# Float8 rounding in the second expert stage: whole pieces between experts, or single steps between VectorE's splits

## The diff under test

The rounding function makes one of its six steps per call. Each of experts 1 to 6 gets one piece: steps 0 to 3 after the splits of chunks 3 to 6, steps 4 and 5 after the low part of the next expert's slots. The third weight is loaded in expert 3 instead of expert 6. VectorE's and SyncE's programs of this stage hold all eight experts one after the other, where a hardware loop ran experts 2 to 5.

```diff
-def round_to_float8(nc, own, src, step, dst):
+def round_to_float8(nc, own, k, src, step, dst):
...
-    own.link(nc.vector.tensor_scalar(step.bitcast(I32), src.bitcast(I32), 0x7F800000, None, ALU.bitwise_and))
-    own.link(nc.vector.tensor_scalar(step, step, least, 1.5 * 2.0 ** (23 - bits), ALU.max, ALU.mult))
-    own.link(nc.vector.tensor_tensor(src, src, step, ALU.add))
-    own.link(nc.vector.tensor_tensor(src, src, step, ALU.subtract))
-
-    own.link(nc.vector.tensor_scalar(step, src, beyond, 0.0, ALU.mult, ALU.mult))
-    return nc.vector.tensor_tensor(dst, src, step, ALU.add)
+    own.wait()
+    if k == 0:
+        own.mark(nc.vector.tensor_scalar(step.bitcast(I32), src.bitcast(I32), 0x7F800000, None, ALU.bitwise_and))
+    if k == 1:
+        own.mark(nc.vector.tensor_scalar(step, step, least, 1.5 * 2.0 ** (23 - bits), ALU.max, ALU.mult))
+    if k == 2:
+        own.mark(nc.vector.tensor_tensor(src, src, step, ALU.add))
+    if k == 3:
+        own.mark(nc.vector.tensor_tensor(src, src, step, ALU.subtract))
+    if k == 4:
+        own.mark(nc.vector.tensor_scalar(step, src, beyond, 0.0, ALU.mult, ALU.mult))
+    if k == 5:
+        return nc.vector.tensor_tensor(dst, src, step, ALU.add)
...
-            PIECES = [("gate", 0, 0), ("gate", 1, 1), ("up", 0, 1), ("up", 1, E - 2), ("down", 0, E - 2), ("down", 1, E - 1)]
+            PIECES = [("gate", 0), ("gate", 1), ("up", 0), ("up", 1), ("down", 0), ("down", 1)]
+            FIRST = 1
...
             def expert(e, g, j):                       # SyncE
-                if prepare and isinstance(e, int) and e == E - 2:
+                if prepare and e == FIRST + 2:
                     sp.wait_ge(r_done, 2)
...
                     nc.vector.tensor_tensor(h_l[:, c, :], hg[:, c, :], f32(h_h[:, c, :]),
                                             ALU.subtract).then_inc(s["h_split"], 1)
+                    if prepare and 3 <= c < 7:
+                        round_piece(e - FIRST, c - 3)
                 if not (isinstance(e, int) and e == E - 1):
                     slots_lo(e + 1)
-                if prepare and isinstance(e, int):
-                    for i, (_, _, at) in enumerate(PIECES):
-                        if at == e:
-                            round_piece(i)
+                if prepare:
+                    for k in (4, 5):
+                        round_piece(e - FIRST, k)
...
-            in_pairs(dve, E, expert)
+            if prepare:
+                for e in range(E):
+                    expert(e, e // 2, e % 2)
+            else:
+                in_pairs(dve, E, expert)
```

More of the change, by code:

```diff
@@ L253, in expert @@
                              ys[0:LASTW, 2, :]).then_inc(s["y_out"], 16)
-            in_pairs(sp, E, expert)
+            if prepare:
+                for e in range(E):
+                    expert(e, e // 2, e % 2)
+            else:
+                in_pairs(sp, E, expert)
             sp.wait_ge(s["y_out"], 32 * E)
@@ L432, in slots_lo, with round_piece @@
                 last.then_inc(s["xs_lo"], 1)
-            def round_piece(i):
-                n, part, _ = PIECES[i]
+            def round_piece(i, k):
+                if i not in range(len(PIECES)):
+                    return
+                n, part = PIECES[i]
                 src, dst = raw_weight(n), prepare[n][1]
@@ L438, in round_piece @@
                 step = spare[:, size["gate"] + size["up"]:][:, 0:size[n] // 2].rearrange("p (k c) -> p k c", k=half)
[L439 to L442, removed]
+                if k == 0:
+                    dve.wait_ge(r_in[n], 16)
+                    wait(dve, r_done, i)
+                at = slice(part * half, (part + 1) * half)
+                last = round_to_float8(nc, rounds, k, src[:, at, :], step, dst[:, at, :])
+                if k == 5:
+                    last.then_inc(r_done, 1)
             rounds = Chain(dve, s["round"])
```

## What the kernel has to compute

```python
x = x + 0.5 * L0_ffn(layernorm(x))     # 8 experts, top 1, capacity 320 slots each
x = x + L0_attn(layernorm(x))
x = x + 0.5 * L0_ffn(layernorm(x))     # the second expert stage
x = x + 0.5 * L1_ffn(layernorm(x))     # float8 weights
x = x + L1_attn(layernorm(x))
x = x + 0.5 * L1_ffn(layernorm(x))

# an expert:   h = gelu(slots @ wi, approximate=False);  out = h @ wo
# float8:      wq = w.astype(jnp.float8_e4m3fn).astype(x.dtype)      gate_w, up_w (256 x 768), down_w (768 x 256)
```

## The kernel as it stood

| | us |
|---|---|
| median of 3 runs | 1486.28 (1484.19 to 1489.39) |
| profiled execution | 1480.53, span 1478.8 |
| PE busy in the span | 1291.2 (87%) |
| DVE, ACT, POOL busy | 916.9, 705.8, 737.8 |
| granted TensorE clock, mean | 0.943 of full speed |

### One profiled run, no edit

How to read it: one execution, slowest core, us unless ns; L and a number is a source line. 1 busy time by engine, 2 the same in 40 slices (tenths; PEclk the granted TensorE clock), 3 DMA queues, 4 the chain that set the end, 5 groups by cost and what they waited for, 6 DMA issues and landing times. The chain is left out here.

```text
span 1478.8 us, 22897 instructions
## 1 busy us (share of the span) xinstructions
PE 1291.2 (87%) x7893; PEld 1004.8 (68%) x7902; DVE 916.9 (62%) x1801; ACT 705.8 (48%) x1610; POOL 737.8 (50%) x655
## 2 busy tenths in 40 slices
PE   5799938998998999985779938978999999999798
PEld 5699833443543443445779836758899999999677
DVE  6365658766666667636676867744656656555565
ACT  3355324545435535422335504437666666666543
POOL 5545444975855865445445525464533233324143
PEclk9999967999999999995889969989999999999999
DMA  7355130000000000004344312011000000000201
GB/s 282 117 165 189 39 100 1 0 1 1 0 1 1 1 1 1 1 0 171 128 149 150 105 48 96 1 57 58 29 1 2 1 0 0 0 1 1 69 15 44
DMA packets 51264, 74.95 MB, mean 51 GB/s; under 512 B 4032, under 2 KB 42080, under 8 KB 51168
## 3 DMA queue, kind: packets, MB, share of 16 engines
q1 hardware_dynamic: 48096, 65.30, 13.5%
q0 software_dynamic: 3072, 8.39, 1.8%
HBM read 57.17 MB, written 16.52 MB: 50 GB/s over the span
## 5 line engine op out<-in xcount | busy, mean ns | idle before, releaser
L855 POOL TENSOR_TENSOR gqa_PS<-gqa_PT 128x512 f32<-128x512 f32 x128 | 160.6, 1277 | 149.8 <-ACT gqa_PT L916 91.9
L959 DVE TENSOR_REDUCE gqa_M<-gqa_A_ps 128x2 f32<-128x1024 f32 x126 | 153.0, 1215 | 68.4 <-PE gqa_A_ps L1107 68.0
L916 ACT ACTIVATE gqa_PT<-gqa_ring 128x512 f32<-128x512 f32 x256 | 139.1, 601 | 90.0 <-PE gqa_ring L1115 83.4
L1402 POOL TENSOR_TENSOR win_E<-win_E,win_inverse 128x512 f32<-128x512 f32 x64 | 66.6, 1041 | 212.4 <-DVE win_inverse L1536 212.4
L285 POOL TENSOR_TENSOR moe_wi_l<-moe_wi_raw,moe_wi_h 128x2048 fp32r<-128x2048 f32 x16 | 74.3, 4642 | 124.3 <-ACT moe_wi_h L319 124.3
L1126 PE MATMUL gqa_V_ps<-gqa_PT,gqa_V 128*64 128x512 f32 x512 | 127.1, 617 | 6.2 <-DVE gqa_sumT L969 4.7
L1441 ACT ACTIVATE win_E<-win_S_ps,win_negmax 128x128 f32<-128x128 f32 x256 | 90.4, 365 | 83.7 <-DVE win_negmax L1532 83.7
L460 DVE CAST moe_h_h<-moe_hg 128x320 fp32r<-128x320 f32 x128 | 67.0, 524 | 79.1 <-ACT moe_hg L336 78.8
L1832 POOL TENSOR_TENSOR ffn_f_l<-ffn_f,ffn_f_h 128x512 fp32r<-128x512 f32 x48 | 62.3, 1300 | 83.3 <-ACT ffn_f_h L1855 83.3
L336 ACT ACTIVATE moe_hg<-moe_bank 128x320 f32<-128x320 f32 x128 | 56.0, 438 | 71.8 <-PE moe_bank L551 70.9
L562 PE MATMUL moe_bank<-moe_h_h,moe_wo_h 128*128 128x320 f32 x256 | 83.3, 326 | 6.9 <-DVE moe_h_l L461 6.9
(11 more groups left out here) (287 smaller groups left out, 3936.1 us busy)
## 6 DMA issues: line engine op xcount, KB each, us to landing
moe_wi_raw<-in_L_ffn_wi SPq DMA_DIRECT2D x16, 1024.0 KB, 5.7
moe_wo_raw<-in_L_ffn_wo SPq DMA_DIRECT2D x16, 1024.0 KB, 8.4
moe_xg<-slots SPq DMA_DIRECT2D x16, 256.0 KB, 7.7
expert_rows<-moe_ys SPq DMA_DIRECT2D x16, 256.0 KB, 2.2
slots<-moe_h_l SPq DMA_DIRECT2D x5, 512.0 KB, 8.6
all_X<-in_L_attn_x SPq DMA_DIRECT2D x4, 512.0 KB, 5.8
win_raw<-in_L_attn_Wo SPq DMA_DIRECT2D x8, 256.0 KB, 2.8
out<-all_X SPq DMA_DIRECT2D x3, 512.0 KB, 3.6
```

The lines of the kernel that those rows point to most:

```text
L855: nc.gpsimd.tensor_tensor(PS[:, i, f, :], PT[:, f, 2 * i, :], PT[:, f, 2 * i + 1, :], ALU.add).then_inc(s["add"], 1)
L916: nc.scalar.activation(PT[:, f, k, :], ring[:, bank_of("S", g, k, f), :], ACT.Exp, scale=SCALE).then_inc(s["ex"], 1)
L959: nc.vector.tensor_reduce(M[:, j, p, :], first_scores(g, j)[:, :, 0:L], AX.X, ALU.max).then_inc(s["mx"], 1)
L1402: nc.gpsimd.tensor_tensor(E[:, t % 2, :, :], E[:, t % 2, :, :], inverse[:, t % 2, :].unsqueeze(2).to_broadcast([P, BLK * PAIRS, KEYS]), AL ...
```

## Measured

| | before | after |
|---|---|---|
| median, 10 runs each | 1485.86 us (1482.07 to 1489.39) | 1493.01 us (1491.59 to 1497.90) |
| profiled execution: span | 1478.8 us | 1493.6 us |
| VectorE busy, instructions | 916.9 us, 1801 | 937.1 us, 1801 |

The account below looks back on a forecast made before the run. TensorE was taken to set the second expert stage's pace wherever VectorE keeps up. Three bad experts at 10.5 us and three at 1 lose 34 us against 22 removed, about 12 us slower: 1497 us, range 1476 to 1509.

Parts of the forecast that it names:

- What the change removes: Second expert stage: TensorE's stalls behind old rounding pieces between experts; about 22 us lost, slow clock included, which the change removes.
- The room ahead of GpSimd: In an undisturbed expert, VectorE's last split ends 0.3 us before GpSimd's splits begin, so the room is 0.3 us, not 3.
- Two instructions held, one by each GpSimd instruction: At chunk 6, GpSimd's two splits each hold up one VectorE instruction: the cast to 824.1, the subtraction to 828.7.
- Every second expert: Experts 1, 3 and 5 go bad; in the following expert steps 4 and 5 take the collisions, leaving VectorE behind again.
- the size of a long expert: Second layer ends near 832 instead of 823.8: 8 us lost, about 2.5 more at the lower clock; three times 10.5.
- The first term: In each bad expert's second layer, 8 us lost waiting for VectorE's held-up splits, before the lower clock's 2.5 us.
- The forecast's way to the other side: Chunk splits slip in ahead of GpSimd or lose one GpSimd instruction, stalls 3 or 4 us each: about 1474 us; faster 0.25.

## Review

### Why the prediction was right in direction, and which term was too large

**The main cause.** The change is slower because four rounding steps ahead of VectorE's last splits push those splits into GpSimd's two weight splits, where each of the two GpSimd instructions holds up one VectorE instruction until it ends. TensorE's second layer then runs dry for 6.6 to 7.4 us in experts 1, 3 and 5, and this costs more than the old stalls between experts that the change removes: in the expert stage the new placement loses 27.6 us and the old one lost 22.1, both against the stage with no rounding on VectorE (143.24 us; 170.81 after, 165.33 before). With all rounding steps left where the change put them and only GpSimd's splits cut from 2048 columns to 64, the kernel took 1458.6 us instead of 1493.0; with the rounding taken off VectorE and GpSimd as it is, 1463.3 us. So the loss takes both.

**What the change removes.** The prediction put the loss of before, whose rounding stands in whole pieces between the experts, at 22 us. Before took 1486.9 us beside 1463.3 without rounding on VectorE, 23.6 us, and in the stage alone 22.1. That term held, and the stalls of 2.27, 7.62 and 6.59 us behind the old pieces are gone from the trace. One row beside it was misread: the granted clocks of 0.88 and 0.87 belong to the stretches around the second stall; the stretch of the first, 722 to 745 us, has 0.93.

**The room ahead of GpSimd.** It said that VectorE's last split may move by 0.3 us, not by the 3 us that TensorE would allow. That held: with only rounding steps 4 and 5 left on VectorE, the last subtraction of expert 2 began 0.07 us after GpSimd's split, took 4.89 us instead of 0.49, and TensorE stalled for 1.33 us.

**Two instructions held, one by each GpSimd instruction.** That held. In experts 3 and 5 they are the cast and the subtraction of chunk 6 (4.68 and 4.67 us in expert 3), as forecast; in expert 1 the subtraction of chunk 6 and rounding step 3 (4.75 and 5.26 us). The Trainium skill, "SBUF — State Buffer", section "Who interferes with whom", says that VectorE and GpSimd share a pair of ports to SBUF that one instruction holds for its whole length, and that a VectorE instruction takes part in this if it runs in a mode that uses both ports, as casts can, or, against a GpSimd instruction that reads SBUF, if it has two inputs in SBUF. By that, both the cast and the subtraction of a split can be held and the low part of the next expert's slots, which has one input in PSUM, is not; the trace agrees: the cast and the subtraction took 4.68 and 4.67 us in expert 3, and the two instructions of the low part 0.88 us from 763.03, across the start of GpSimd's split at 763.10.

**Every second expert.** The forecast was experts 1, 3 and 5, and they are the long ones: 25.62, 25.28 and 26.36 us. An expert after a long one starts with VectorE caught up, so its last split ends at 763.1, just as GpSimd begins, and steps 4 and 5 take the two collisions (4.34 and 5.25 us) while TensorE is fed. They end at 773.4, and the expert after that starts behind. The prediction laid this last step to steps 4 and 5, which is only part of it. In an undisturbed expert the first cast is itself held by GpSimd's second split and ends 9.4 us after GpSimd began (802.99 to 812.38 in before); behind steps 4 and 5 it ends 10.6 us after (763.10 to 773.68). So they add 1.2 us, and expert 1, which has no such steps ahead of it, was long too. Whether experts 3 and 5 would be long without those 1.2 us was not run.

**The step that missed is the size of a long expert.** The prediction put one at 8 us of lost time and 2.5 us at the lower clock, 10.5 in all, the experts between at 1 us each, and so 34 us against 22: 12 us slower. Against the same stretches of the run with no rounding on VectorE, the long experts lost 9.1, 8.8 and 10.0 us and the others 0.3, 0.3 and nothing. TensorE's stalls were 6.6, 7.4 and 7.4 us, so the rest, slow clock included, is 2.5, 1.4 and 2.6 us (the granted clock is 0.80, 0.86 and 0.81 there). The first term was about 1 us too large in each. The trace of expert 3 shows how it overlaps the second: TensorE starts on chunk 6 at 790.11 at the lower clock, and by the time it asks for chunk 7, at 791.88, VectorE has ended that split (791.69). The prediction had the second layer wait for chunk 7 as well and added the slow clock on top. Its terms come to 34.5 us; the stage lost 27.6: 27.9 in the long experts instead of 31.5, 0.6 in the others instead of 3, and the stretch ahead of all rounding was 0.9 us shorter (20.90 us against 21.77), for which the runs show no cause. The whole kernel became 7.15 us slower, not 12.

**The forecast's way to the other side**, splits that slip in ahead of GpSimd or lose only one of its instructions, did not come about: two are lost in each long expert.

What stays open: each kernel's trace is of one execution. In that of after, the last subtraction of an expert between two long ones began 0.48, 0.48 and 0.57 us ahead of GpSimd's split; half a microsecond later it would have met it. How often it does so in the executions that were only timed isn't known. The four early steps without steps 4 and 5 were not run either.

### What to carry to other kernels

Slack is to be measured against every engine that the instruction competes with, not only against the engine that waits for its result: here TensorE left 3 us and GpSimd's next instruction 0.3. Where VectorE and GpSimd both work on SBUF, look at when GpSimd's long instructions start, and try to put the VectorE work that nobody waits for inside them, one instruction to each, so that it is that work that is held up. The runs show this for rounding steps 4 and 5 alone: held for 4.2 to 5.3 us each, with 0 to 1.3 us of TensorE stall an expert; a kernel with all six steps placed so was not run. VectorE was 62% busy before, and yet had no free room where the change put its work, because its free time there lay under the instructions of an engine that holds it up.

### What the runs showed that was not expected

Held time counts as busy. VectorE ran the same 1801 instructions before and after, but its busy time rose from 916.9 to 937.1 us; in a long expert it is 23.44 us busy of 25.28, and with GpSimd's splits cut to 64 columns the same work in that interval takes 11.76 us. A row's minimum beside its maximum shows it (304 ns and 4686 ns for the cast), its share of the span does not.

GpSimd waits too: the split that found VectorE at rounding step 2 (0.95 us, from 779.80) is shown with 5.17 us instead of 4.64. The Trainium skill, "SBUF — State Buffer", section "Who interferes with whom", says that the order of issue decides who is blocked; the trace agrees, in both directions.

With no rounding on VectorE the stage ran at a granted clock of 1.00 from its second interval on. Behind the 7.40 us stall of after, the granted clock is 0.50 from 790.54 to 793.51, the lower of the two levels (1.2 GHz), and the matmuls of the second layer start 0.27 us apart, where those of an undisturbed expert start 0.15 us apart (816.99 and 817.14 in before):

```profile
790.54 0.47 PE L584 MATMUL moe_bank<-moe_h_h,moe_wo_l 128*128 128x320 f32 x1
790.81 0.47 PE L584 MATMUL moe_bank<-moe_h_l,moe_wo_h 128*128 128x320 f32 x1
791.08 0.47 PE L584 MATMUL moe_bank<-moe_h_h,moe_wo_h 128*128 128x320 f32 x1
...
791.88 0.50 PE L584 MATMUL moe_bank<-moe_h_h,moe_wo_h 128*128 128x320 f32 x1
```
